# Projection with per-sequence low-rank adapters on one core: new order of the steady loop's last multiplications and of the start

**Profile.** How to read it: one execution, slowest core, us unless ns; L and a number is a source line. 1 busy time by engine, 2 the same in 40 slices (tenths; PEclk the granted TensorE clock), 3 DMA queues, 4 the chain that set the end, 5 groups by cost and what they waited for, 6 DMA issues and landing times.

```text
span 731.0 us, 14674 instructions
## 1 busy us (share of the span) xinstructions
PE 716.8 (98%) x4170; PEld 641.9 (88%) x4170; DVE 549.5 (75%) x1014; ACT 356.6 (49%) x1175; POOL 156.1 (21%) x111
## 2 busy tenths in 40 slices
PE   5999999999999999999999999999999999999997
PEld 4988999889999889999889999889999889999886
DVE  5989788777788777788777788777788777788752
ACT  3466554554444554443554443554444454444443
POOL 5300132221122221122221122221122221122210
PEclk9999999999999999999999999999999999999999
DMA  9957677755667655667655667655567655667441
GB/s 203 173 162 229 211 210 213 210 168 166 160 181 205 196 168 167 158 181 206 197 168 166 159 183 204 196 170 166 158 183 205 198 168 165 158 183 204 145 130 58
DMA packets 124006, 130.33 MB, mean 178 GB/s; under 512 B 13393, under 2 KB 107602, under 8 KB 123986
## 3 DMA queue, kind: packets, MB, share of 16 engines
q1 hardware_dynamic: 123986, 130.10, 63.2%
HBM read 79.70 MB, written 50.33 MB: 178 GB/s over the span
## 4 chain that ended last, share of the span: by engine, by line
PE 91%; SPq 3%; DVE 2%; ACT 2%; issue 1%; DMA 1%; DVEq 0%
PE prod L630 29%; PE right L630 25%; PE main L630 19%; PE edge L630 18%; DMA a_raw<-in_L_cond_lora_A_w 1%; SPq L240 1%; ACT h_stat L512 1%; DVE x_turned L827 1%; SPq L233 0%; SPq L255 0%; SPq L264 0%; DVE b_turned L877 0%; ACT h_stat L519 0%; DVE t L936 0%; ACT xh L482 0%
## 5 line engine op out<-in xcount | busy, mean ns | idle before, releaser
L630 PE MATMUL prod<-t,s 128*128 128x512 f32 x696 | 162.5, 389 | 0.0
L630 PEld LDWEIGHTS prod<-t,s 128*128 128x128 f32 x696 | 130.6, 188 | 27.2
L462 POOL TENSOR_TENSOR s<-xl,s 128x1024 fp32r<-128x1024 f32 x29 | 70.6, 2436 | 389.2 <-PE right L630 381.6
L630 PE MATMUL right<-wh,xh 128*128 128x512 f32 (+1 forms) x512 | 119.3, 384 | 1.3 <-ACT wh L525 0.9
L512 ACT CAST h_stat<-h_high 32x32 fp32r<-32x32 f32 x512 | 110.4, 216 | 7.2
L630 PEld LDWEIGHTS right<-wh,xh 128*128 128x128 f32 x512 | 92.7, 188 | 19.2 <-issue 1.3
L453 POOL TENSOR_TENSOR s<-xh 128x1024 fp32r<-128x1024 f32 x29 | 70.1, 2417 | 146.9 <-PE prod L630 93.7
L502 ACT COPY h_low<-edge 128x32 f32<-128x32 f32 x64 | 11.9, 185 | 145.8 <-PE edge L630 145.4
L630 PE MATMUL edge<-wh,xh 128*128 128x288 f32 (+1 forms) x512 | 78.8, 296 | 0.0
L827 DVE STREAM_TRANSPOSE x_turned<-x_raw 128x1024 f32<-128x1024 f32 x64 | 75.6, 1218 | 3.3 <-DMA x_raw<-in_x 3.3
L630 PE MATMUL main<-wh,xh 128*128 128x288 f32 (+1 forms) x512 | 77.6, 294 | 0.0
(11 more groups left out here) (90 smaller groups left out, 1061.1 us busy)
## 6 DMA issues: line engine op xcount, KB each, us to landing
x_raw<-in_x SPq DMA_DIRECT2D x256, 128.0 KB, 3.3
out<-res SPq DMA_DIRECT2D x64, 512.0 KB, 3.0
b_moving<-b_bounce SPq DMA_DIRECT2D x192, 128.0 KB, 3.1
b_bounce<-b_split SPq DMA_DIRECT2D x64, 256.0 KB, 2.3
a_raw<-in_L_cond_lora_A_w SPq DMA_DIRECT2D x128, 64.0 KB
b_raw<-in_L_cond_lora_B_w SPq DMA_DIRECT2D x128, 64.0 KB, 1.9
w_raw<-in_L_cond_base_weight SPq DMA_DIRECT2D x16, 128.0 KB, 4.0
w_raw<-in_L_cond_base_weight SPq DMA_DIRECT2D x8, 256.0 KB, 8.0
```

Of the source, the lines that this page charges most:

```text
L462: nc.gpsimd.tensor_tensor(s4[:, :, :], xl[:, 0].bitcast(F32), s2[:, :, :].bitcast(F32), ALU.subtract).then_inc(s4_ready, 1)
L630: return nc.tensor.matmul(bank, stationary, moving, start=first, stop=last, skip_group_check=True)
```

**Timings so far.**

| | us |
|---|---|
| median of 3 runs | 731.72 (731.61 to 732.21) |
| the profiled execution's own time | 732.86 |
| span of its profile | 731.0 |
| TensorE matmul busy | 716.8 (98%) |
| TensorE weight load busy (beside the matmuls) | 641.9 (88%) |
| VectorE busy | 549.5 (75%) |
| ScalarE busy | 356.6 (49%) |
| GpSimd busy | 156.1 (21%) |

**Computes.**

```python
def reference(x, ids, base_weight, base_bias, lora_A_w, lora_B_w):
    # x (128, 64, 1024) f32, ids (128,) in 6..15, base_weight (1024, 1024)
    # lora_A_w (32, 16, 1024), lora_B_w (32, 1024, 16)
    result = jnp.einsum('bsd,od->bso', x, base_weight) + base_bias
    A = lora_A_w[ids]
    Bw = lora_B_w[ids]
    h = jnp.einsum('bsd,brd->bsr', x, A)
    lora_out = jnp.einsum('bsr,bor->bso', h, Bw)
    return x + (result + lora_out)
```

**Modification.** In the steady loop, the last high products are put in another order: the right half of the second tile is multiplied in the same loop over `k` as its main and edge parts, before `h_done[1]`, and only the right half of the first tile stays behind. Main and edge of the first tile alternate for each `k`. At the start, GpSimd adds the identity to panels 2 and 3 ahead of part of the adapters' indices; VectorE and ScalarE take some operations in another order; and TensorE's first right-half products are split into high, x-low and w-low parts that are interleaved between the two tiles and groups. The number and the shapes of the instructions stay the same.

```diff
--- before.py
+++ after.py
@@ -431,14 +431,13 @@
             nc.gpsimd.tensor_copy(ids_f[:, :], ids_in[:, :]).then_inc(ids_step, 1)
             pool.wait_ge(ids_step, 1)
             nc.gpsimd.tensor_scalar(ids_neg[:, :], ids_f[:, :], 0.0, float(NADAPT), ALU.is_lt, ALU.mult).then_inc(ids_step, 1)
+            add_panel(2)
+            add_panel(3)
             pool.wait_ge(ids_step, 2)
             nc.gpsimd.tensor_tensor(ids_f[:, :], ids_f[:, :], ids_neg[:, :], ALU.add).then_inc(ids_step, 1)
             pool.wait_ge(ids_step, 3)
             nc.gpsimd.tensor_scalar(ids_ok[:, :], ids_f[:, :], 0.0, float(NADAPT - 1), ALU.max, ALU.min).then_inc(ids_step, 1)
             pool.wait_ge(ids_step, 4)
-
-            add_panel(2)
-            add_panel(3)
             for g in range(2, NW // 2):
                 pool.wait_ge(w_landed[2 * GROUP_ORDER[g]], 16 * NQ)
                 for n in (2 * g, 2 * g + 1):
@@ -550,8 +549,8 @@
             for n in range(2, 6):
                 high_w(n)
             high_a(0, 0, True)
+            high_w(6)
             high_a(0, 1, True)
-            high_w(6)
             high_w(7)
             keep_h_low(0, 0)
             high_b(0, 0, True)
@@ -571,14 +570,14 @@
             high_b(1, 1)
             keep_first(0, 0)
             keep_second(0, 0)
-            high_x(2, 0, 0)
-            high_x(2, 0, 1)
             keep_h_low(1, 0)
             high_h(1, 0)
             keep_h_low(1, 1)
             spread_rest(1, 0)
+            high_x(2, 0, 0)
             high_h(1, 1)
             spread_rest(1, 1)
+            high_x(2, 0, 1)
             keep_first(1, 1)
             keep_second(1, 1)
             high_a(2, 0)
@@ -689,16 +688,28 @@
                     multiply(main[t][:, 0:g.main], xh[:, b, t, k, :], wl1[:, k, g.main_cols[t]])
                 return low
 
-            def right_group(t, g):
-
-                cols = slice(2 * P * g, 2 * P * g + 2 * P)
-                high = slice(H2_AT + cols.start, H2_AT + cols.stop)
+            def group_cols(g):
+
+                return slice(2 * P * g, 2 * P * g + 2 * P), slice(H2_AT + 2 * P * g, H2_AT + 2 * P * g + 2 * P)
+
+            def group_high(t, g):
+
+                cols, high = group_cols(g)
+                pe.wait_ge(xh_ready, t + 1)
                 pe.wait_ge(w_high_ready, 2 * g + 2)
                 for k in range(KT):
                     multiply(right[t][:, cols], xh[:, 0, t, k, :], wh[:, k, high], first=g == 0 and k == 0)
+
+            def group_x_low(t, g):
+
+                cols, high = group_cols(g)
                 pe.wait_ge(xl_ready, t + 1)
                 for k in range(KT):
                     multiply(right[t][:, cols], xl[:, t, k, :], wh[:, k, high])
+
+            def group_w_low(t, g):
+
+                cols, high = group_cols(g)
                 pe.wait_ge(w_ready, 2 * g + 2)
                 for k in range(KT):
                     mm = multiply(right[t][:, cols], xh[:, 0, t, k, :], wl2[:, k, cols])
@@ -739,12 +750,18 @@
             pe.wait_ge(x_is_turned, 1)
             for _ in range(FILLERS):
                 multiply(prod[0][:, :], s1[:, 0, :], s1[:, 0:HALF // P, :], first=True, last=True)
-            pe.wait_ge(xh_ready, 1)
-            right_group(0, 0)
-            pe.wait_ge(xh_ready, 2)
-            right_group(1, 0)
-            right_group(0, 1)
-            right_group(1, 1)
+            group_high(0, 0)
+            group_x_low(0, 0)
+            group_high(1, 0)
+            group_w_low(0, 0)
+            group_w_low(1, 0)
+            group_high(0, 1)
+            group_high(1, 1)
+            group_x_low(0, 1)
+            group_x_low(1, 0)
+            group_x_low(1, 1)
+            group_w_low(0, 1)
+            group_w_low(1, 1)
             plain_main(0, 0, 1, 6)
             plain_edge(0, 0, 0)
             plain_main(0, 0, 0, 8).then_inc(xl_used[0], 1)
@@ -798,16 +815,18 @@
                         main_low(SKEW, t, wh if t == 0 else t4, H1_AT if t == 0 else Q, k)
                         mm = edge_low(SKEW, t, wh if t == 0 else t4, H1_AT if t == 0 else Q, k)
                     mm.then_inc(xl_used[t], 1)
-                for t in range(2):
-                    for k in range(KT):
-                        mm = edge_high(SKEW, b, t, k)
-                    mm.then_inc(h_done[t], 1)
-                    for k in range(KT):
-                        main_high(SKEW, b, t, k)
+                for k in range(KT):
+                    main_high(SKEW, b, 0, k)
+                    mm = edge_high(SKEW, b, 0, k)
+                mm.then_inc(h_done[0], 1)
+                for k in range(KT):
+                    right_high(b, 1, k)
+                    main_high(SKEW, b, 1, k)
+                    mm = edge_high(SKEW, b, 1, k)
+                mm.then_inc(h_done[1], 1)
                 pe.wait_ge(first_ready, p)
-                for t in range(2):
-                    for k in range(KT):
-                        right_high(b, t, k)
+                for k in range(KT):
+                    right_high(b, 0, k)
                 lora(p, 0)
                 if not one_more:
                     lora(p, 1)
@@ -951,14 +970,14 @@
             nc.vector.memset(s1[:, :, :].bitcast(F32), 1.0).then_inc(s1_filled, 1)
             turn_x(0, 0, True)
             turn_w(0)
+            turn_w(1)
             low_x(0, 0, 0, True)
-            turn_w(1)
+            turn_x(0, 1, True)
             low_w(0)
             low_w(1)
-            turn_x(0, 1, True)
             turn_w(2)
+            turn_w(3)
             low_x(0, 0, 1, True)
-            turn_w(3)
             dve.wait_ge(bias_split, 1)
             nc.vector.tensor_tensor(bias_parts[:, 1, :], bias_in[:, :], bias_parts[:, 0, :].bitcast(F32),
                                     ALU.subtract).then_inc(bias_split, 1)
@@ -969,11 +988,11 @@
             low_w(4)
             low_w(5)
             turn_a(0, 0, True)
+            turn_w(6)
             turn_a(0, 1, True)
-            turn_w(6)
             low_a(0, 0)
+            turn_w(7)
             low_a(0, 1)
-            turn_w(7)
             low_w(6)
             low_w(7)
             turn_b(0, 0, True)
@@ -1000,14 +1019,14 @@
             low_b(1, 0)
             low_b(1, 1)
             second_table(0)
+            turn_h(1, 0)
             turn_x(2, 0)
+            low_h(1, 0)
             turn_x(2, 1)
-            turn_h(1, 0)
+            turn_h(1, 1)
             second_table(1)
-            low_h(1, 0)
-            turn_h(1, 1)
+            low_h(1, 1)
             fourth_table(0)
-            low_h(1, 1)
             turn_a(2, 0)
             turn_a(2, 1)
             low_x(2, 0, 0)
@@ -1024,8 +1043,8 @@
             low_b(2, 1)
             sums(3, 1, False)
             third_table(0)
+            turn_h(2, 0)
             third_table(1)
-            turn_h(2, 0)
             turn_a(3, 0)
             turn_a(3, 1)
             low_h(2, 0)
```

**Estimate beforehand.** TensorE, 98% busy, was taken as the bound: 11 us of pair waits plus 2 in the last pair, less 2 for pace and 1.35 at the start, gave +9 to +10 us, less some doubt: 740 us, 733.5 to 743.5.

**After the run.** The kernel now needs 8.6% more time.

The changed kernel took 794.4 us (median of 6 runs, 792.84 to 797.36) beside 732.19 us for the kernel before (median of 6): a ratio of 1.0857, with a 95% interval of 1.0840 to 1.0873. The forecast was 740 us, from 733.5 to 743.5.

A forecast was written before the change was run, and what follows sets the result against it.

The forecast's parts named there:

- TensorE bounds the kernel and waits for nothing in the steady pairs: Whole kernel: TensorE is 98% busy, without waits in steady pairs, so the change acts only through waits and matmul pace.
- TensorE waits about 0.3 us in each pair for the second tile's `h_stat`, 0.4 with the slower multiplication behind it: Steady pairs, before the second tile's lora: wait 0.3 us plus 0.1 for slower multiplication; about 28 pairs, 11 us.
- The late chain costs nothing but that wait: Steady pairs: ScalarE's second-tile chain ends near 419.64 instead of 418.32; only TensorE's wait of about 0.3 us was charged.
- Alternating main and edge gives back an estimated 0.08 us a pair: Steady pairs' matmuls: alternating banks may pace them slightly better, 0.08 us a pair, 2 us in all.
- The start gains 1.35 us: Start: x rounding moves behind the first tile's chain, removing a 1.35 us wait; later adapter indices may take part back.
- The last pair loses 2 us: Last pair: lora of the second tile comes before s4, so about 2 us more is lost.
- The strongest way to the other side: Second tile's chain shortens by some tenths, no wait arises, better pace and start stay: 728.5 us; faster given 0.15.

**Why the prediction was wrong.**

The change made the kernel 62 us slower, 794.4 us instead of 732.2, mainly because it moved one short VectorE instruction into the time of a GpSimd instruction that holds it up. In each steady pair the second tile's edge product ends later, so ScalarE's chain for `h_stat` ends later, and with it the rounding of the next adapter matrix that ScalarE does behind that chain. VectorE's subtraction for that matrix (`low_a`) then starts 0.4 us inside GpSimd's subtraction for `s4` and takes 2.28 us instead of 0.42. So VectorE reaches the sum `u2` late, which empties the PSUM bank for the last of TensorE's four products of the next pair, and this product waits up to 1.3 us for it. With GpSimd made to start `s4` after `low_a`, and nothing else altered, `low_a` came as late as in the changed kernel but took 0.43 us, and the kernel took 753.7 us; with the same overlap made in the kernel before, by moving that one statement, `low_a` took 2.21 us and the kernel 769.7 instead of 731.9 (one run). So about 41 of the 62 us are the overlap; made alone in the kernel before, it cost 38.

Point by point:

- *TensorE bounds the kernel and waits for nothing in the steady pairs.* Right before the change; it no longer held after it.
- *TensorE waits about 0.3 us in each pair for the second tile's `h_stat`, 0.4 with the slower multiplication behind it.* Right: 0.30 us and 0.40 instead of 0.29 us for that multiplication, though the 0.39 us that the forecast went by belonged to a narrower one (256 columns, not 288). The chain had the forecast length of 4.21 us.
- *The late chain costs nothing but that wait.* This is the step that failed: what lies behind the late chain was put at nothing, and it cost 41 us. The sum followed ScalarE up to the last copy into `h_stat` and stopped there. The next instructions of the same queue, `high_a`, and `low_a` behind it on VectorE, were late too. The trace before had the margin in it: `low_a` ended at 419.20 and GpSimd's `s4` began at 419.73, 0.53 us later, while the chain was forecast to move by 1.3 us and TensorE's `s4` product, which lets GpSimd begin and comes ahead of the new wait, not at all. Moved by 1.32 us, `low_a` would start near 420.10 us, 0.37 us inside `s4`; measured were 0.40.
- *Alternating main and edge gives back an estimated 0.08 us a pair.* No row gave that figure, and it was not borne out: the reordered high blocks took 6.13 us (415.85 to 421.98) instead of 6.07 for the same five blocks (4.24 for main and edge and half of 3.65 for the right halves), and with the second tile's right half taken out of the loop again, but main and edge still alternating, the pair took 21.91 us beside 21.92 before, and the kernel 736.9 us.
- *The start gains 1.35 us, a wait for `h_stat` that goes, and the later adapter indices may take part of that again.* Wrong: the wait for the first tile's `h_stat` in the second plain pair went, but TensorE waited 0.75 us in the same place for the transfer of `b_moving`, the adapter matrix B, and went on at 63.15 us instead of 63.06. This transfer was issued at 59.34 us, and at 59.22 before, so the wait for `h_stat` very likely hid it there. The adapters were asked for at 21.84 instead of 19.43 us, but of these 2.4 us no more than 0.12 are left at that transfer. Behind it a wait of 0.32 us for `h_stat` came new, and the steady loop began 0.6 us later instead of 1.35 us earlier.
- *The last pair loses 2 us.* Right: a wait of 1.99 us. The product behind it then took 3.14 us instead of 1.99, since the granted clock fell; that was not foreseen.
- *The strongest way to the other side, no wait at all and 728.5 us.* It did not occur: the wait came, in the forecast size. The range, up to 743.5 us, had no place for a second engine held up.

Direction right, size wrong: 8 us forecast, 62 measured. Some 41 us are the overlap that the sum left out. Even without it, with GpSimd made to wait for `low_a`, the kernel took 753.7 us, above the range: its span was 21.0 us longer than before, where the forecast terms came to 9 to 10. Of the 21.0, 15.0 came in the steady pairs (0.56 us each, where 0.4 less 0.08 had been put), 1.7 in the first steady pair, 3.7 at the end instead of 2, and 0.6 at the start instead of a gain of 1.35.

What the trace shows is what the Trainium skill states in "SBUF — State Buffer", section "Who interferes with whom", and in its "Summary: rules for kernel authors": a VectorE instruction with two SBUF inputs contends with a GpSimd instruction that reads SBUF, and the second one to start is blocked until the first ends. By that rule the one that comes second should bear all of it. The trace agrees: `low_a` ends 0.28 us behind the end of `s4`, while `s4` takes 2.40 us with or without it. And the additions from PSUM, which read only one operand from SBUF, kept their 0.68 or 0.69 us beside `s4` in the kernel before (at 419.60 and 420.87, with `s4` running from 419.73 to 422.13), as much as behind it in the changed kernel (0.68 us at 429.04).

**What to carry to other kernels.**

When a change makes one chain of a queue later, follow that queue past the instruction of interest to the next ones that another engine waits for, and set their new times against what GpSimd does then. When a wait goes, look for what it hid: here a transfer due at the same time kept the start from gaining anything. A margin of half a microsecond between a two-operand VectorE instruction on SBUF and a long GpSimd instruction was here all that kept the two apart, a dependency that the program doesn't name; a semaphore that lets GpSimd start behind it cost TensorE no wait for `s4` here, and gave back 41 us. Read the group's mean and longest times in VectorE's rows: this kind of hold-up stands in the profile as a longer instruction, and only its consequence as a wait.

**What the runs showed of the hardware that was not expected.**

The hold-up stood in the profile as busy time of VectorE: 25.6 us of `low_a` became 77.8, so that VectorE's share of the span stayed at 75% although it did the same work in a longer span.

After a wait of 2 us TensorE ran at a lower granted clock in some places and not in others. Windows of the changed kernel with `s4` made to start behind `low_a`, at its end (behind a wait of 1.99 us), and of the changed kernel with the second tile's right half taken out of the loop, at its start (around a wait of 1.95 us, and the stretch behind it); the columns are length, busy time of TensorE, its weight loads, VectorE, ScalarE and GpSimd, then the granted clock, the DMA share and GB/s:

```profile
744.00:748.00 4.00, 4.00 (x11) 2.74 (x11) 1.35 (x3) 0.00 (x0) 0.00 (x0) 0.58 0.26 105
```

```profile
18.00:22.00 4.00, 2.05 (x18) 1.88 (x17) 4.00 (x6) 2.09 (x2) 1.45 (x4) 1.00 1.13 220
22.00:26.00 4.00, 4.00 (x36) 4.00 (x35) 3.44 (x3) 1.04 (x1) 2.52 (x8) 1.00 1.06 202
```

In the first the mean clock was 0.58 of full speed, most of the way down to the lower of the two levels, 1.2 GHz, and the eight multiplications took 3.53 us instead of 1.99. In the second it stayed at 2.4 GHz. In the start of the changed kernel a wait of 1.93 us was followed by a mean of 0.63. Later in the second of these runs, a wait of 2.06 us for a transfer was followed by 0.64 and then 0.50 (63.1 to 67 us), and the next lora group came 1.5 us later than before; in the kernel before, a wait of 1.35 us at the same place was followed by 1.00. In the last pair of the changed kernel and of the first of these runs the lower clock added 1.2 to 1.5 us; what decides between the two outcomes stays open here.
